# q of the causal rounds projected as first halves and second halves of four heads

## The edit

The weights are laid out anew on chip: one tile of 128 columns holds the first halves (32 columns) of all four heads, the other the second halves. Each is projected once for each half of the tokens ("a" and "b"), and the products with cosine and sine are combined between the two tiles in a new buffer and in rp1, so the turned copies of q are gone. The first tile gives the first half of every head, the second tile the second half. The projections stand at other steps, and so do the high and low halves. The spreading transfers are of 32 partitions, 24 a round instead of 12. The weights are loaded at the start by nine transfers instead of one, and the sine table by five. The full diff:

```diff
@@ -18,13 +18,15 @@
 B, S, D = 4, 1024, 128
 NT = S // P
 HKV, G, HD = 4, 4, 64
+HH = HD // 2
 E, HID = 8, 256
 TOPK = 2
 CAP = B * S // 8
 NTOK = B * S
 NTT = NTOK // P
-WQK = 2 * 2 * P + 2 * HD + HD
-W_K = 4 * P
+WQK = 2 * P + 2 * HD + HD
+W_K = 2 * P
+WIN = 2 * 2 * P + 2 * HD + HD
 W_V = W_K + 2 * HD
 SLOTS = 8
 YSLOTS = 16
@@ -67,7 +69,7 @@
 EARLY = {4: (0,), 5: (1,), 6: (2,), 7: (3,), 8: (4, 5)}
 LATE = {0: (6,), 1: (7,), 2: (8,), 3: (9,)}
 ROW_AT = 5
-READER = {"max": "V", "row": "A", "k": "V", "v": "V", "q": "V", "r": "V", "turn": "V", "out": "V", "in2": "V", "gap": "-"}
+READER = {"max": "V", "row": "A", "k": "V", "v": "V", "a": "V", "b": "V", "turn": "V", "out": "V", "in2": "V", "gap": "-"}
 
 
 def reader(entry):
@@ -75,12 +77,11 @@
     return READER[entry[0]]
 
 
-PROJ = {0: ("k", 0), 2: ("k", 1), 4: ("q", 0, 0), 6: ("r", 0, 0), 8: ("q", 0, 1), 9: ("r", 0, 1), 11: ("v",),
-        13: ("q", 1, 0), 15: ("r", 1, 0), 17: ("q", 1, 1), 19: ("r", 1, 1)}
+PROJ = {0: ("k", 0), 2: ("k", 1), 6: ("a", 0), 8: ("b", 0), 10: ("a", 1), 11: ("b", 1), 13: ("v",)}
 OUTP = {21: ("turn", 0), 23: ("turn", 1), 25: ("turn", 2), 27: ("turn", 3), 30: ("out", 0), 33: ("out", 1)}
 
-HIGH_AT = {5: 0, 12: 1, 22: 2}
-LOW_AT = {6: 0, 15: 1, 25: 2}
+HIGH_AT = {4: 0, 14: 1, 15: 2}
+LOW_AT = {4: 0, 15: 1, 17: 2}
 
 
 INPUT_AT = {0: {29: (1, 0)}, 1: {31: (1, 1)}, 4: {29: (2, 0)}, 5: {31: (2, 1)}, 8: {33: (3, 0)}, 9: {29: (3, 1)}}
@@ -131,7 +132,7 @@
     return sum(1 for e in entries if (e[0] != "gap" if eng is None else reader(e) == eng))
 
 
-ROTATED = [("k", 1), ("r", 0, 1), ("r", 1, 1)]
+ROTATED = [("k", 1), ("b", 1), ("b", 1)]
 
 def flat(steps):
     return [e for st in steps for e in st]
@@ -331,6 +332,7 @@
         ph0, pl0 = (probs16[:, k, :, :].rearrange("p (r a) n -> p r (a n)", a=2) for k in range(2))
         rsum = sb("rsum", [P, NT])
         wkv = sb("wkv", [P, 2, 2, WQK], F16)
+        rp2 = sb("rp2", [P, 512])
         vb = sb("vb", [P, 2, NT, VW], F16)
         pmax = sb("pmax", [P, 2, 2 * NT])
         hmax = sb("hmax", [P, 2, NT])
@@ -404,7 +406,7 @@
 
         N1V = 4
         eps_in, eps_set = sem("eps_added"), sem("eps_set")
-        NCONST, NLATE = 2, 7
+        NCONST, NLATE, NWRAW = 2, 11, 9
         block = ctx.enter_context(nc.Block())
 
         def bc_mod(b, k):
@@ -439,13 +441,20 @@
             sp.dma_start(wqkv[:, :], w_qkvT).then_inc(qw_in, 16)
             sp.dma_start(wproj[:, :], w_projT).then_inc(qw_in, 16)
             load_nat(1)
-            sp.dma_start(wraw, w_kv.rearrange("h p n -> p h n")).then_inc(wraw_in, 16)
+            for pair in range(2):
+                for half in range(2):
+                    src = w_kv[:, :, 2 * P * pair:2 * P * pair + P].rearrange("h p (g a f) -> p h g a f", g=2, a=2)
+                    dst = wraw[:, :, half * P + HD * pair:half * P + HD * pair + HD].rearrange("p h (g f) -> p h g f", g=2)
+                    for g in range(2):
+                        sp.dma_start(dst[:, :, g, :], src[:, :, g, half, :]).then_inc(wraw_in, 16)
+            sp.dma_start(wraw[:, :, W_K:], w_kv[:, :, 4 * P:WIN].rearrange("h p n -> p h n")).then_inc(wraw_in, 16)
             sp.dma_start(woraw, w_o.rearrange("h p n -> p h n")).then_inc(wo_in, 16)
             late = 0
             for dst, src in ((bpb[:, :], b_proj.partition_broadcast(P)), (g1T[:, :], g1.rearrange("(p o) -> p o", o=1)),
                              (gb2[:, :], g2.partition_broadcast(P)),
                              (rbb[:, :], router_b.partition_broadcast(P)), (rw[:, :], router_w),
-                             (cosb[:, :, :], cos_t), (sinb[:, :, :], sin_t)):
+                             (cosb[:, :, :], cos_t), (sinb[:, 1, :], sin_t[:, 1, :]),
+                             *[(sinb[HH * g:HH * g + HH, 0, :], sin_t[HH:HD, 0, :]) for g in range(G)]):
                 sp.dma_start(dst, src).then_inc(late_in, 16)
                 late += 1
             assert late == NLATE
@@ -464,17 +473,21 @@
                                  (kC[HD:P, p, :], kB[0:HD, p, :])):
                     sp.dma_start(dst, src).then_inc(qk_in, 16)
 
-            def spread_q(n, p, c):
-
-                landed = (qk_in, q1_in)[c]
+            def spread_q_high(n, p, pair, c):
+
+                landed = (qk_in, q1_in)[pair]
                 sp.wait_ge(r_hi, 3 * n + 2 + c)
-                for h in range(2):
-                    src = qhi[HD * h:HD * h + HD, c, :]
-                    sp.dma_start(qB[0:HD, p, 2 * c + h, :], src).then_inc(landed, 16)
-                    sp.dma_start(qA[HD:P, p, 2 * c + h, :], src).then_inc(landed, 16)
+                for g in (2 * pair, 2 * pair + 1):
+                    src = qhi[HH * g:HH * g + HH, c, :]
+                    sp.dma_start(qA[HD + HH * c:HD + HH * c + HH, p, g, :], src).then_inc(landed, 16)
+                    sp.dma_start(qB[HH * c:HH * c + HH, p, g, :], src).then_inc(landed, 16)
+
+            def spread_q_low(n, p, pair, c):
+
+                landed = (qk_in, q1_in)[pair]
                 sp.wait_ge(r_lo, 3 * n + 2 + c)
-                for h in range(2):
-                    sp.dma_start(qA[0:HD, p, 2 * c + h, :], qlo[HD * h:HD * h + HD, c, :]).then_inc(landed, 16)
+                for g in (2 * pair, 2 * pair + 1):
+                    sp.dma_start(qA[HH * c:HH * c + HH, p, g, :], qlo[HH * g:HH * g + HH, c, :]).then_inc(landed, 16)
 
             def spread_row(read, p, g):
 
@@ -505,8 +518,10 @@
             for it in range(2):
                 load_round(it, it)
             spread_k(0, 0)
-            spread_q(0, 0, 0)
-            spread_q(0, 0, 1)
+            for pair in range(2):
+                for spread in (spread_q_high, spread_q_low):
+                    spread(0, 0, pair, 0)
+                    spread(0, 0, pair, 1)
             spread_row(start(0, "A"), 0, 0)
 
             def round_loads(it, p, first, last, ahead):
@@ -523,10 +538,12 @@
                     spread_k(it + 1, 1 - p)
                 spread_row(row_of(2), p, 2)
                 if not last:
-                    spread_q(it + 1, 1 - p, 0)
+                    for pair in range(2):
+                        for spread in (spread_q_high, spread_q_low):
+                            spread(it + 1, 1 - p, pair, 0)
+                            spread(it + 1, 1 - p, pair, 1)
                 spread_row(row_of(3), p, 3)
                 if not last:
-                    spread_q(it + 1, 1 - p, 1)
                     spread_row(row_of(4), 1 - p, 0)
                 for c, h in INPUT_AT.get(it, {}).values():
                     if h == 1:
@@ -852,7 +869,7 @@
                     act.wait_ge(a_PV, t - 2)
                 act.activation(ph0[:, r, :], pf0[:, r, :], ACT.Copy).then_inc(a_ph, 1)
                 if t == 2:
-                    act.wait_ge(wraw_in, 16)
+                    act.wait_ge(wraw_in, 16 * NWRAW)
                     act.activation(wsplit[:, :, 0, :], wraw, ACT.Copy).then_inc(w_hi, 1)
                 if t == 3:
                     act.wait_ge(wo_in, 16)
@@ -1102,7 +1119,7 @@
 
                 dst = side_banks[bank]
                 kind = e[0]
-                if kind in "kqrv":
+                if kind in "kabv":
                     if e == ("k", 0):
                         pe.wait_ge(loads_in[p], 32 * (n // 2) + 32)
 
@@ -1114,7 +1131,7 @@
                                                wkv[:, p, c, W_V:W_V + HD], start=(k == 0), stop=(k == 2))
                         return mm
                     h = e[-1]
-                    w0 = W_K if kind == "k" else (2 * e[1] + (kind == "r")) * P
+                    w0 = {"a": 0, "b": P, "k": W_K}[kind]
                     for k, (c, a) in enumerate(halves):
                         mm = pe.matmul(dst, wkv[:, p, c, w0:w0 + P], xs[:, p, a, h * 512:(h + 1) * 512],
                                        start=(k == 0), stop=(k == 2))
@@ -1122,9 +1139,9 @@
                 if kind == "max":
                     g = e[1] % G
                     if g == 0 and e[2] == 0:
-                        pe.wait_ge(qk_in, 144 * n + 144)
+                        pe.wait_ge(qk_in, 240 * n + 240)
                     if g == 2 and e[2] == 0:
-                        pe.wait_ge(q1_in, 96 * n + 96)
+                        pe.wait_ge(q1_in, 192 * n + 192)
                     w = min(4, PIECES[e[2]][0][0] + 1 - 4 * PIECES[e[2]][0][1]) * P
                     for k, (i, h) in enumerate(PIECES[e[2]]):
                         diag = h == i // 4
@@ -1179,7 +1196,7 @@
                     return
                 before(entries, i, base, prior)
                 bank = i % SB
-                nxt = e[0] in ("k", "q", "r", "v") or (e[0] in ("max", "row") and e[1] >= G)
+                nxt = e[0] in ("k", "a", "b", "v") or (e[0] in ("max", "row") and e[1] >= G)
                 prev = e[0] in ("turn", "out")
                 if prev:
                     if e == ("turn", 0):
@@ -1190,7 +1207,7 @@
```

(25 more changed lines are left out.)

## What the kernel has to compute

```python
def _neg_half(x):
    x1, x2 = jnp.split(x, 2, axis=-1)
    return jnp.concatenate([-x2, x1], axis=-1)

q = (x @ wq).reshape(b, t, HQ, K)          # HQ = 16, K = 64
k = (x @ wk).reshape(b, t, HKV, K)         # HKV = 4
v = (x @ wv).reshape(b, t, HKV, V)
q = q * cos + _neg_half(q) * sin
k = k * cos + _neg_half(k) * sin
qg = q.reshape(b, t, G, HKV, K)            # G = 4
scores = jnp.einsum('btghk,bThk->bghtT', qg, k)
scores = jnp.where(mask, scores, -jnp.inf) / np.float32(np.sqrt(K))
p = jax.nn.softmax(scores, axis=-1)
out = jnp.einsum('bghtT,bThv->btghv', p, v).reshape(b, t, HQ * V)
return out @ wo
```

## Baseline

| | before |
|---|---|
| median time | 1298.94 us |
| span of the profiled execution | 1294.5 us |
| TensorE busy (matmul) | 1113.5 us, 86% |
| VectorE busy | 1040.6 us, 80% |
| GpSimd busy | 1000.8 us, 77% |
| ScalarE busy | 870.3 us, 67% |
| DMA queue of SyncE | 46128 packets, 81.21 MB |
| share of the chain that ended last | TensorE 68%, VectorE 15%, GpSimd 7% |

### Its profile

The page is one execution under the profiler, slowest core; times in us unless marked ns, Lnnn a source line. Parts: engine busy times, 40 slices in busy tenths (PEclk is TensorE's granted clock), DMA queues, the critical chain, the costliest instruction groups (busy, mean ns, idle before and its releaser), DMA issues.

```text
span 1294.5 us, 36076 instructions
## 1 busy us (share of the span) xinstructions
PE 1113.5 (86%) x14984; PEld 837.8 (65%) x14984; DVE 1040.6 (80%) x2168; ACT 870.3 (67%) x1508; POOL 1000.8 (77%) x795
## 2 busy tenths in 40 slices
PE   4879896899999999999999999999999996500991
PEld 2768784466777767777677776776777775500881
DVE  5688765889898898899989989888898875691675
ACT  3756572598888898888889888888888893100330
POOL 3656865699899988989999888898888995236454
PEclk8999997899999999999999999999999998555996
DMA  6250002231221212222122221222221200031793
GB/s 224 46 148 2 2 18 81 76 78 39 70 63 52 68 39 54 63 65 72 38 55 63 58 78 40 59 56 58 62 49 29 52 2 2 0 118 59 225 300 144
DMA packets 49246, 90.84 MB, mean 70 GB/s; under 512 B 8896, under 2 KB 19136, under 8 KB 48832
## 3 DMA queue, kind: packets, MB, share of 16 engines
q1 hardware_dynamic: 46128, 81.21, 22.1%
q0 software_dynamic: 2960, 7.38, 2.2%
HBM read 43.96 MB, written 13.01 MB: 44 GB/s over the span
## 4 chain that ended last, share of the span: by engine, by line
PE 68%; DVE 15%; POOL 7%; issue 4%; SPq 2%; ACT 2%; DMA 2%; POOLq 0%; DVEq 0%; ACTq 0%
PE psS L1206 9%; PE psS L1205 9%; PE psS L1227 5%; PE psS L1228 5%; PE psO L1119 5%; PE psS L1229 5%; PE psO L1131 5%; PE psT L1131 4%; PE psT L1154 3%; POOL rows_in L741 2%; PE psS L1209 2%; PE psT L1119 2%; PE psT L1148 2%; DVE pmax L1609 2%; POOL probs L653 2%
## 5 line engine op out<-in xcount | busy, mean ns | idle before, releaser
L713 POOL TENSOR_TENSOR probs<-arena,probs 128x512 f16<-128x512 f32 x576 | 656.1, 1160 | 80.8 <-ACT probs L911 77.9
L923 ACT ACTIVATE arena<-psS 128x512 f32<-128x512 f32 x576 | 337.9, 587 | 105.5 <-PE psS L1206 59.4
L911 ACT ACTIVATE probs<-arena 128x512 f16<-128x512 f32 x576 | 361.3, 627 | 14.6
L1227 PE MATMUL psS<-vb,probs 128*128 128x65 f16 x2304 | 302.3, 192 | 3.3 <-POOL probs L713 1.0
L1228 PE MATMUL psS<-vb,probs 128*128 128x64 f16 x2304 | 303.6, 194 | 0.0
L1229 PE MATMUL psS<-vb,probs 128*128 128x65 f16 x2304 | 301.7, 192 | 0.0
L1227 PEld LDWEIGHTS psS<-vb,probs 128*128 128x128 f16 x2304 | 220.1, 97 | 69.9 <-issue 15.0
L1205 PE MATMUL psS<-arena 128*128 128x512 f16 (+3 forms) x768 | 249.7, 325 | 0.2 <-DMA arena<-hrow 0.2
L1228 PEld LDWEIGHTS psS<-vb,probs 128*128 128x128 f16 x2304 | 215.4, 97 | 50.9
L1206 PE MATMUL psS<-arena 65*128 65x512 f16 (+3 forms) x768 | 245.5, 328 | 0.0
L1229 PEld LDWEIGHTS psS<-vb,probs 128*128 128x128 f16 x2304 | 216.7, 98 | 0.0
(11 more groups left out here) (267 smaller groups left out, 2641.7 us busy)
## 6 DMA issues: line engine op xcount, KB each, us to landing
arena<-arena SPq DMA_DIRECT2D x240, 128.0 KB, 2.4
arena<-w_exp_dram SPq DMA_DIRECT2D x40, 384.0 KB, 4.1
arena<-xnT_d SPq DMA_DIRECT2D x16, 512.0 KB, 3.6
wkv<-w_d SPq DMA_DIRECT2D x16, 352.0 KB, 4.0
rows_in<-arena POOLq DMA_DIRECT2D x1, 2580.0 KB, 21.2
arena<-rows_in SPq DMA_DIRECT2D x40, 64.5 KB, 3.2
arena<-x_dram SPq DMA_DIRECT2D x4, 512.0 KB, 5.3
hres<-x_dram SPq DMA_DIRECT2D x4, 512.0 KB, 5.3
```

Of the source, the lines that this page charges most:

```text
L713: pool.tensor_tensor(pl[:, r, :], pf[:, r, :], ph[:, r, :], ALU.subtract).then_inc(lo_P, 1)
L911: act.activation(ph[:, s % RING, :], pf[:, s % RING, :], ACT.Copy).then_inc(b_hi, 1)
L923: act.activation(pf[:, s % RING, :], score_banks[s % SCORES], ACT.Exp).then_inc(b_exp, 1)
L1227: pe.matmul(dst, high, vb[:, p, j, 0:OW], start=first, stop=False, skip_group_check=True)
```

## A guess before measuring

TensorE was taken to bound the rounds: 41.6 us less work would give about 1257 us. Stalls for late q and its queue, and VectorE, left 10 to 16 us of gain: 1286 us, range 1266 to 1306.

## Measured

Slower: a run takes 12.4% more time than it did.

The changed kernel took 1462.33 us where the kernel before took 1299.98 us, each the median of four runs: 162 us more. The ratio is 1.124, with a 95% interval of 1.120 to 1.128, so it is 12.4% slower. One run of either kernel lay far outside (2270.37 and 4000.68 us) and isn't used in the ratio.

What follows compares the result with a forecast made beforehand.

Steps and rivals of the forecast that it cites:

- TensorE set the pace: Attention rounds: TensorE busy 238.1 of 240 us, so only work it loses shortens a round, down to GpSimd's 50.1 us.
- four projections fewer: TensorE, each round: four of eight q projections go, 0.65 us each, saving 2.6 us a round, 41.6 us in sixteen.
- the 54 us that the prediction took: Length of an attention round before the change, with 50.1 us of GpSimd work and 49.0 us of VectorE work in it.
- VectorE keeps its twelve operations of 512 columns on q: VectorE, each round: its work on q stays at twelve operations of 512 columns; no added cost was given.
- The late second half: Second q low half moves from GpSimd step 25 to 17; TensorE stalls 1.5 to 2 us at next head's first maximum.
- 0.5 us at the row behind it: Twelve more transfers queue ahead of the next head's row, about 7.7 us, which can cost another 0.5 us five steps later.
- that lead: GpSimd's second q low half perhaps ends at 586.5 instead of 588.4, if it runs 2 us earlier in the faster round.
- The sum: Saving of 2.6 us a round less both stalls and a little for VectorE: about 0.6 to 1 us a round left.
- VectorE "takes a little": VectorE, near 95% busy, takes a little of the gain as well; no separate size given.

## Review

### Why the prediction was wrong

The prediction was 1286 us, 14 us faster, and the kernel took 1462 us. The main cause of the loss is that q comes late and in twice the transfers. With the 12 old transfers of 64 partitions in their old order, and the first pair of heads waiting for one tile alone, the changed kernel took 1382.3 us: 80 of the 162 us. The second cause is one VectorE operation that GpSimd holds up. With its second operand read from PSUM the kernel took 1411.0 us, 51 us less. With both edits it took 1335.0 us, 127 us less, and 35 us over the kernel before remain, whose cause is open. Two steps of the prediction failed: the stall for the late q was sized too small, and the new VectorE operation was priced like the old ones.

**TensorE set the pace, and four projections fewer: right.** There are 192 fewer matmuls, 0.65 us for each group of three. But a gain of 2.6 us a round shows only while TensorE is the engine that never waits. It waited for 2.3 us in 600 before, and for about 80 us in 600 after. The round before was 52.7 us long, not the 54 us that the prediction took.

**"VectorE keeps its twelve operations of 512 columns on q": right in number, wrong in price.** The sum gave them no new cost. Two of the twelve now read both inputs from SBUF, rp1 and the new buffer. Those took 2461 ns on average from 400 to 1000 us, and up to 5.8 us, where their neighbours with one operand in PSUM took 0.69 us. The same operation took 0.68 us whenever GpSimd was idle, as in the stretch ahead of the first round, and 687 ns with the second operand from PSUM. Two more operations with both inputs in SBUF, put into the kernel before, took 2342 ns each and cost 60 us. The Trainium skill, in SBUF — State Buffer, section "Who interferes with whom", says that a VectorE instruction with two SBUF inputs contends with a GpSimd instruction that reads SBUF, because its second input comes through the interface that the two engines share. The trace agrees: 0.68 us against 3.55 us, by what GpSimd was doing. The add behind this operation is the last to read a PSUM bank that TensorE needs, and TensorE stood still for it for up to 5.0 us.

**The late second half: the mechanism was right, the size was not.** This is the term behind the main cause. The prediction had a stall of 1.5 to 2 us a round where TensorE makes the first row maximum of the next round's first head, and 0.5 us at the row behind it. In one round the first was 3.90 us, and 38.3 us in 600 over all, which is 4.0 us a round. The sum took GpSimd to be 2 us earlier in a faster round, and that lead never came. GpSimd idled for want of work shortly ahead of it, and its second low half ended at 532.88 us, 1.15 us behind the end of the work that TensorE had before the maximum. Without those 2 us the prediction's own terms are 588.4 us for the low half, 0.55 us of issue and 2.4 us to landing, against 587.5 us for the maximum: 3.85 us. The other stall isn't why: with the subtraction from PSUM this wait was still 37.5 us in 600.

The transfers are the second part of it. With the first pair no longer waiting for the second low half, and the subtraction from PSUM, the kernel took 1376.5 us, 34.5 us less than with the subtraction alone; TensorE then waited 13.4 us in 600 for the row of the round's last head, where it had waited 1.7 us in the changed kernel with the longer stall ahead of it. From there to the 12 old transfers in their old order was another 41.5 us. The queue issues a transfer about every 0.63 us, of 32 partitions as of 64, so 24 of them are 15 us a round, and that row stands behind them. The Trainium skill, in DMA: Bandwidth & Descriptors, section "Issuing engines are not separate DMA queues", calls the time that a sequencer needs to start a transfer usually small beside the transfer. Here it was 0.6 us beside 2.0 us to landing, and a row of 2 KB waited behind fourteen of them.

**The sum did not follow from its terms.** A gain of 2.6 us less a stall of 1.5 to 2 us and one of 0.5 us leaves 0.1 to 0.6 us a round, 2 to 10 us in all and about 1289 to 1297 us, not the 0.6 to 1 us a round that the forecast used. That is a slip of a few microseconds beside a miss of 176.

**The clock was missing from the sum.** The granted clock was 1.00 from 400 to 1000 us before and 0.93 after. After a wait of 2.69 us, with TensorE busy for 1.88 of 4 us, it stood at 0.57 on average, and three projection matmuls took 1.23 us instead of 0.81. Busy time per round, from the same 600 us, was 595.83 x 52.7/600 = 52.3 us before and 515.78 x 62.1/600 = 53.4 us after, in spite of the 2.6 us removed. That makes an estimate of 3.7 us a round for the clock. It is a rough one: in the kernel with both edits, at a clock of 1.00, the same reckoning leaves 1.0 us (560.63 us busy in 600, a round of 54.3 us), which can't be the clock's. Idle time of 8.7 us less 0.4 before, plus 3.7, less 2.6, are the 9.4 us that a round is longer; this adds up by construction and is no check of the estimate. As the clock was 1.00 again with both edits, its loss is a consequence of the two causes and no third one.

**VectorE "takes a little": not shown to be so small.** With both causes taken out the kernel is still 35 us over the kernel before, where by the prediction's estimate 42 us less were to be had: 77 us have no cause shown. TensorE then waited 17.6 us in 600 for VectorE's normalization and 11.5 us for GpSimd. The reads of the projections stand closer together than they did, as do GpSimd's two low halves of q, at steps 15 and 17 instead of 15 and 25. VectorE also waits for k's low half before it can rotate the first projection, 5.7 us in 600 in that kernel, which it didn't in the kernel before. That this order is what costs was not tried by itself and stays open. The first step of the rounds also started 4.2 us later in that kernel, and 7.3 us later in the changed one, where the first such wait for k's low half was 2.78 us.

### What to carry to other kernels

- An operation's price is by where its operands lie as well as by its columns: 2.46 us with both in SBUF and 0.69 us with one in PSUM here. Before a VectorE operation with both inputs in SBUF goes into a stretch where GpSimd runs without a break, look at what it would wait for and at who waits behind it, and try it with one operand in PSUM.
- Count transfers and not bytes on the queue that issues them, and look at what stands behind them; a split that makes every consumer need both halves moves the deadline to the later half.
- Where an engine is 99% busy, a saving on it can be small beside what new waits cost: 2.6 us a round were saved here, 8.3 us of waits came, and the granted clock went from 1.00 to 0.93 with them.

### What the runs showed of the hardware

- A VectorE operation with both inputs in SBUF often isn't let in at the end of the GpSimd operation that is running. While L1623 took 3.55 us GpSimd went through the operations that started at 508.97, 510.09 and 511.21 us; only the one at 512.40 us was held up, and took 1.52 us instead of 1.16. Of the 32 subtractions of the changed kernel 15 took 0.68 us, 4 got in behind the first GpSimd operation (1.05 to 1.66 us), and 13 took 3.3 to 5.8 us.
- GpSimd was hardly slowed: its small subtractions took a mean of 1169 ns after and 1160 ns before.
- To issue a transfer within SBUF cost SyncE 0.59 us with 32 partitions and 64 KB, and 0.60 us with 64 partitions and 128 KB. The landing took 2.0 and 2.4 us.
